# Graph network on one core: the bucket addresses of a tail round in one register load instead of two

## The edit

`add_last` takes the number of slots to load. In the loop of the tail it is called once a pass, at `a = 0`, for slots 3 to 5 of the round before and slots 0 to 2 of the pass's own, twelve words from the place where the first of the two loads began; the sums of the pass index that one list. The two calls outside the loop keep three slots.

```diff
-            def add_last(r, a):
+            def add_last(r, a, n=THREE):
                 _, bases = nc.values_load_multi_w_load_instructions(
-                    node_base[0:1, bass.ds(2 * (r * SLOTS + a), 2 * THREE)], engines=[mybir.EngineType.DVE], min_val=0,
+                    node_base[0:1, bass.ds(2 * (r * SLOTS + a), 2 * n)], engines=[mybir.EngineType.DVE], min_val=0,
                     max_val=NB * P,
                     skip_runtime_bounds_check_because="the table holds 128 times a count of at most 49 buckets")
-                return [[agg[:, h, bass.ds(bases[2 * k + h], P)] for h in range(2)] for k in range(THREE)]
+                return [[agg[:, h, bass.ds(bases[2 * k + h], P)] for h in range(2)] for k in range(n)]
...
                 for a in (0, THREE):
                     for u in range(THREE):
                         hot_nodes(r, a + u)
-                        if u == 0:
-                            sums = add_last(r if a else r - 1, THREE - a)
-                        last_sums(r if a else r - 1, THREE - a + u, sums[u])
+                        if a + u == 0:
+                            sums = add_last(r - 1, THREE, SLOTS)
+                        last_sums(r if a else r - 1, THREE - a + u, sums[a + u])
```

## The program it belongs to

```python
h = x @ W_in2f
Wij = ssp(f_ij @ W_f1 + b_f1) @ W_f2 + b_f2
Wij = Wij * rcut_ij[:, None]
x_ij = h[idx_j] * Wij
agg = jax.ops.segment_sum(x_ij, idx_i, num_segments=n_atoms)
out = ssp(agg @ W_o1 + b_o1) @ W_o2 + b_o2
...
x = _layernorm(x + out)
```

## The kernel as it stood

| | |
|---|---|
| Time, median of 3 runs | 4558.19 us (4553.25 to 4558.51) |
| Profiled execution, its own time | 4559.59 us |
| Its span in the trace | 4557.8 us |
| Busy: TensorE / VectorE / ScalarE / GpSimd | 75% / 62% / 36% / 71% |
| Loop of the tail, from the trace | about 4388 to 4485 us, a pass every 7.47 us |

### Profiler output for the unedited kernel

One profiled execution on the slowest core, in us unless ns is written; L12 is line 12 of the kernel. 1 busy time (PEld: TensorE's weight loads), 2 busy tenths in 40 slices (PEclk: granted clock), 3 DMA queues, 4 the chain that ended last, 5 costly groups with the idle time before them and its releaser, 6 DMA issues.

```text
span 4557.8 us, 99877 instructions
## 1 busy us (share of the span) xinstructions
PE 3397.3 (75%) x23422; PEld 2845.7 (62%) x23422; DVE 2807.2 (62%) x7939; ACT 1643.5 (36%) x2837; POOL 3241.0 (71%) x3402
## 2 busy tenths in 40 slices
PE   6677777777667767677667767767689888888877
PEld 5666666666566666666556666666555566666665
DVE  5677756656466666666545555555544576777776
ACT  3232223323222333232223333333365555655523
POOL 6777777777677777777677777777667777777730
PEclk8889889899799999998888888888855699999999
DMA  7777777777577777777555555555433576766673
GB/s 258 168 187 183 182 187 185 185 187 182 142 178 185 186 183 184 183 184 186 141 146 150 152 152 149 152 152 149 138 88 92 131 171 164 172 168 172 165 183 99
DMA packets 730807, 752.43 MB, mean 165 GB/s; under 512 B 124399, under 2 KB 632328, under 8 KB 730590
## 3 DMA queue, kind: packets, MB, share of 16 engines
q0 software_dynamic: 146432, 382.32, 31.0%
q1 hardware_dynamic: 474398, 315.72, 30.4%
q10 hardware_dynamic: 109888, 53.39, 4.1%
HBM read 584.33 MB, written 166.72 MB: 165 GB/s over the span
## 4 chain that ended last, share of the span: by engine, by line
POOL 37%; issue 29%; DMA 12%; PE 9%; DVE 7%; DVEq 3%; ACT 2%; POOLq 1%; SPq 1%; ACTq 0%
POOL G L742 31%; DMA G<-B_table,idx 8%; POOL sorted_messages L745 5%; DMA sorted_messages<-G,idx 3%; PE PX L1329 2%; PE PX L1357 1%; PE PT L1369 1%; PE PO L1349 1%; DVE hot L1786 1%; PE PO L1097 1%; DVE M L1816 1%; DVEq L1792 1%; ACT hT L994 1%; DVE hotT L1779 0%; PE PX L1413 0%
## 5 line engine op out<-in xcount | busy, mean ns | idle before, releaser
L742 POOL DMA_INDIRECT G<-B_table,idx x2496 | 2382.7, 955 | 818.6 <-issue 731.5
L1097 PE MATMUL PO<-hot,M 128*128 128x126 f32 x9984 | 1465.2, 308 | 100.3 <-ACT M L924 98.8
L1097 PEld LDWEIGHTS PO<-hot,M 128*128 128x128 f32 x9984 | 1387.7, 222 | 186.0 <-ACT M L924 126.8
L924 ACT ACTIVATE M<-M 128x1024 f32<-128x1024 f32 x624 | 659.6, 1057 | 1905.4 <-DVE M L1816 1894.7
L1816 DVE TENSOR_TENSOR M<-PX,G 128x1024 f32<-128x1024 f32 x624 | 763.7, 1224 | 927.9 <-DMA G<-B_table,idx 851.6
L745 POOL DMA_INDIRECT sorted_messages<-G,idx x832 | 807.4, 970 | 277.2 <-issue 218.3
L1117 PE MATMUL PX<-A,hotT 126*128 126x256 bf16 x2496 | 419.5, 295 | 380.5 <-DVE M L1816 350.2
L1117 PEld LDWEIGHTS PX<-A,hotT 126*128 126x128 bf16 x2496 | 238.5, 104 | 467.5 <-issue 322.5
L1779 DVE TENSOR_SCALAR hotT<-rel,node_of 126x512 bf16<-126x512 bf16 x834 | 314.4, 377 | 27.7 <-PE PO L1349 15.2
L1798 DVE TENSOR_TENSOR agg<-agg,PO 128x84 f32 (+1 forms) x624 | 158.8, 254 | 267.6 <-issue 170.0
L1329 PE MATMUL PX<-hT,wf 20*128 20x512 f32 x418 | 292.2, 785 | 16.4 <-DMA hT<-in_fT 16.4
(11 more groups left out here) (263 smaller groups left out, 3905.6 us busy)
## 6 DMA issues: line engine op xcount, KB each, us to landing
rel<-relative_targets SPq DMA_DIRECT2D x834, 126.0 KB
hT<-sorted_messages SPq DMA_DIRECT2D x312, 258.0 KB
sorted_messages<-inv ACTq DMA_DIRECT2D x404, 129.0 KB
G<-B_table,idx POOLq DMA_INDIRECT x2496
A<-A_table SPq DMA_DIRECT2D x624, 63.0 KB
A_table<-node_w SPq DMA_DIRECT2D x96, 192.0 KB
sorted_messages<-G,idx POOLq DMA_INDIRECT x832
B_table<-node_w SPq DMA_DIRECT2D x96, 128.0 KB
```

The costliest lines, as they stand in the source:

```text
L742: pool.indirect_dma_start(out=G[:, u, j * H:(j + 1) * H], out_offset=None, in_=B_d[l][:, :], in_offset=at).then_inc(s_G[u], 16)
L924: act.activation(M[:, u % 2, :], M[:, u % 2, :], ACT.Relu).then_inc(s_M, 1)
L1097: mm = pe.matmul(PO[:, s, h * WIN3:(h + 1) * WIN3].rearrange("p (r w) -> p r w", r=3), M[:, s, j * H + h * P:j * H + (h + 1) * P], hot[:, ...
```

## Forecast, written ahead of the run

VectorE was taken to set the pace in the tail, with the long load's wait exposed. Thirteen rounds of 1.36 us more for the longer load less 0.17 us for the removed one gave 15.5 us slower: 4573 us, range 4558 to 4578.

## On the chip

New time over old: 1.0042, so close to no change.

The changed kernel takes 4576.3 us as the median of five runs (4573.94 to 4578.22) against 4558.19 us of the kernel before (4553.25 to 4560.19): a ratio of 1.0042, 95% interval 1.0031 to 1.0053. It is slower by 18.1 us. The profiled execution has a span of 4573.9 us against 4557.8 us.

A forecast was written before the change was run, and what follows sets the result against it.

The forecast's parts named there:

- a load longer by 1.36 us: Loop's load for slots 3 to 5, twelve words for six: 2.79 us, 1.36 us more than now, nothing covering it, thirteen rounds.
- a load less that had cost 0.17 us: Loop's load for slots 0 to 2 removed: sum starts 0.60 us after its compare, not 0.77; 2.2 us gained in all.
- The estimate of the load: Twelve-word load in the tail's loop: 0.305 us plus 11 x 0.226 us for further words, 2.79 us.
- The guess behind it: Register loads: words taken singly off a 16-byte line, 1.435 us for six; the short load fits if four go together.
- The removed load: Load for slots 0 to 2 in the tail's loop: removing it gives 0.17 us a round, 2.2 us in all.
- A price of 0.07 us a further word: Rival for the loop's twelve-word load: change costs 13 x (0.41 - 0.17) = 3 us, kernel 4561 us; no separate chance given.
- A load that is long only for its place behind the loop's branch: Rival: twelve words cost the loop's long load nothing more, only 2.2 us gained, kernel 4556 us; no separate chance given.

## Afterwards

### Why the prediction was right, and its sum 2.6 us short

The forecast was 4573 us, from a sum of 15.5 us more: 13 passes, each with a load longer by 1.36 us and a load less that had cost 0.17 us. Measured were 4576.3 us, 18.1 us more than the 4558.19 us before. The two terms were right in cause and nearly in size; a third, TensorE's clock, was not in the sum.

**The main cause: the one load that was left takes more than twice as long as the two it replaced cost in exposed time.** In the tail VectorE sets the pace, and behind the first compare of a pass VectorE can do nothing until the addresses are in registers. That load went from 1.41 to 2.73 us with twelve words for six, and the idle time behind it from 1.24 to 2.57 us, thirteen times: 17.2 us. With the load moved 8 bytes down to a 16-byte line, and two words more, it took 1.32 us, and the kernel took 4555.78 us, as long as the kernel before (4556.43 us beside it). The change lost its time to the address at which the load begins.

**The estimate of the load held.** It said 2.79 us for twelve words, from 0.305 us for the first and 0.226 us for each further one; 2.73 us were measured. The guess behind it was that words are fetched one by one unless four of them begin on a 16-byte line. Five shapes of load fit about 0.1 us at the start, and 0.22 us for each single word or 0.25 us for each four: off a line six words 1.41 and twelve 2.73 us; from a line six words 0.81, eight 0.61 and fourteen 1.32 us. The load of twelve words also shows that one that starts off a line doesn't fall into step when it reaches the next line: ten of its words lie beyond one, and it costs twelve singles. The grouping by four is a fit to these times; no record in the trace shows the single fetches, and no start other than on a line or 8 bytes off one was measured for these longer loads.

The Trainium skill, in "Runtime: NRT & Kernel Launch", section "Instruction fetch mechanics", puts a register load, there one of the runtime's own, at about 200 ns a register even in bulk. The loads off a line agree (1.41 us for six, 2.73 us for twelve); those on a line don't, with eight registers in 0.61 us, and there the measurement decides.

**The removed load was worth what was said.** Forecast were 0.17 us a pass. Without it the sum in the middle of a pass starts 0.60 us after its compare instead of 0.77 us: 2.2 us in thirteen passes. Its 0.81 us were mostly hidden before: it ran from 4444.4 to 4445.2 us while VectorE was at work until the end of the compare at 4445.40 us, so taking it away could give little more.

**The rivals fell.** A price of 0.07 us a further word would have left the kernel at 4561 us. A load that is long only for its place behind the loop's branch would have cost nothing more; but eight words at that place, from a 16-byte line, took 0.61 us, and that kernel, otherwise the one before, took 4547.04 us against 4556.43 us.

**What the sum left out: TensorE's clock.** The forecast had no term for TensorE's products becoming slower. In the changed kernel TensorE is idle for 1.7 to 2.5 us in a pass instead of 1.2 us, and in eight of thirteen passes it was then granted 1.2 GHz instead of 2.4 GHz for a time; the 24 recorded products behind that gap took up to 4.62 us, in the first pass 5.28 us, instead of 3.12 us. Compares then waited for them, which put them off by 5.1 us in all. With four products of no use put into that gap the granted clock was 1.00 throughout, these waits were gone and the loop of thirteen passes fell from 117.25 to 112.1 us, although the register load stayed as long. The Trainium skill says in "TensorE: Matmul & The Clock Gate", section "What's actually happening", that the clock's default is the throttled one and that activity releases it. The traces here agree: 0.89 over the loop with the longer gaps, 1.00 with the gaps partly filled.

**Where the numbers don't close.** The loop of the profiled execution grew by 19.95 us and the medians by 18.1 us. So against the loop the sum was 4.5 us short and not 2.6 us, and the loop's growth alone would have put the kernel at 4578.1 us, at the very end of the range of 4558 to 4578 us: that the time came nearer to the forecast is luck. The rest of the program, which the change doesn't touch, was 3.9 us shorter in that one execution, no more than the 4.3 us by which the five runs of the changed kernel differ among themselves. Against the 4556.43 us that the kernel before took when it was run again later (median of 22), the loss would be 19.9 us, close to the loop's, but the changed kernel was not run beside those.

### What to carry to other kernels

The length of a register load goes by where it begins as well as by how many words it reads: work out the start address of each one from the program, and where it lies 8 bytes off a 16-byte line, try reading a few words more from the line itself. Before two loads are merged, ask which of them is exposed; here the one behind the loop's branch was paid in full and the other almost hidden, so the merge moved cheap words to the dear place. And when a wait on one engine grows, look at the granted clock of the engine that then stands idle: its work may take longer too.

### What the runs showed of the hardware that was not expected

Eight words from a 16-byte line took 0.61 us, less than six words from a line (0.82 us) and than six off one (1.41 us): reading more was quicker. Twelve words cost twelve single words when they began 8 bytes off a line, though ten of them lay beyond the next line. TensorE kept a granted clock of 1.00 with idle gaps of 1.2 us in passes of 7.47 us, and of 1.6 to 1.7 us in passes of 8.61 us with four useless products; it fell to half speed in eight of thirteen passes, not in all, with gaps of 1.7 to 2.5 us. In all four passes with a gap of 2.5 us it fell; of those with 1.9 to 2.0 us, it fell in some and not in others.
